# Expert stages of a two-layer attention and mixture-of-experts kernel: up and gate weights become the stationary operand

## The chip, the core and the metric

The kernel runs on one core of a Trainium2 chip. The core has a matrix engine (PE, TensorE; PEld in a profile is its weight load), a vector engine (DVE), a scalar engine (ACT), GpSimd (POOL) and a queue engine (SP). They run beside each other and wait for each other on semaphores. The metric is the device time of one execution in microseconds (us), lower is better.

A matmul on PE has two operands: the stationary one (128 x up to 128) is loaded into the array first, the moving one (128 x up to 512 columns) is then streamed through it, and the product goes to PSUM. The rows of the product belong to the columns of the stationary operand. With float32 operands the program's one matmul shows in the trace as two weight loads and two matmuls.

## The reference, cut to what matters

Two layers, each an attention and then a mixture of experts (the two expert stages here), on 8 x 256 tokens of width 128, in float32:

```python
x = x + _L0_xattn_ref(_layernorm(x), ctx_1024, ...)
x = x + _L0_ffn_ref(_layernorm(x), gate_w, w1, w2, w3)
x = x + _L1_xattn_ref(_layernorm(x), ctx_1024, ...)
x = x + _L1_ffn_ref(_layernorm(x), gate_kernel, w0, w1, wo)

# _L0_ffn_ref: every token goes to its two best of 8 experts (128 -> 512 -> 128)
h = jax.nn.silu(x @ w1[e].T) * (x @ w3[e].T)
out = out + w_tok[:, None] * (h @ w2[e].T)
# _L1_ffn_ref: the same shape, weights stored the other way round
```

## The kernel before

The tokens, each twice (once for each of its two experts), are sorted by expert into 39 tiles of at most 128 rows (`SLOTS = 39`). Which expert a tile belongs to is known only at run time: it stands in `expert_of`, which an engine reads into a register (`value_load`, a `TENSOR_LOAD` in the trace) to address the weights of all 8 experts, which lie in `w_exp` (up, gate and down weights: index 0, 1 and 2).

An expert stage (`ffn_*`, one for each layer) handles the 39 tiles in a software pipeline that is written out by hand, engine by engine, tile by tile:

- SP (`ffn_sync`, L1289) loads the rows of a tile from DRAM into `s_rows`, four buffers deep.
- PE (`ffn_tensor`) transposes the rows (L1380); ACT copies them to `s_rowsT` (L1343, two buffers).
- PE multiplies (L1388): the 128 transposed rows are stationary, and the 512 columns of the up weights, then of the gate weights, are moving. A row of the product is a token.
- ACT takes silu of the up product (L1355); DVE multiplies it with the gate product (L1536) into `s_hid`.
- PE transposes the four 128 x 128 pieces of `s_hid` (L1399), since the next product needs the hidden units on the partitions; ACT copies them to `s_hidT` (L1349).
- PE multiplies with the down weights (L1408), four matmuls with `s_hidT` pieces stationary that add up in one PSUM tile; DVE copies it to `s_out` (L1531).
- POOL scatters `s_out` to the tokens' places in DRAM by an indirect DMA (L1326), after DVE has worked out the places (L1543 to L1553).

PE's own order in an iteration t is: transpose rows t+1, up and gate of t, the register for t+1, transposes of the hidden rows of t-1, down of t-2. A stage begins and ends with a barrier of all engines or a wait on all scatters; the mixing of the results follows.

Of the kernel before, what the change touches and what calls it, by code (L numbers as in the profile page):

```python
# [22 lines left out]
P = 128  # L23
# [7 lines left out]
FC = F // P  # L31
# [138 lines left out]
def build(nc, a, out):  # L170

    L = [Layer(0), Layer(1)]
    with ExitStack() as ctx:
# [143 lines left out]
        s_hidT = sb("s_hidT", [P, 2, F])  # L317
# [923 lines left out]
        def ffn_sems(n):  # L1241
            names = ("expd route_step placed wt_done wt_copied rows_t rows_taken up_done act_done hid_done hid_t "
                     "hidT_taken down_done out_taken dest_step mixed stored").split()
# [16 lines left out]
        hidT_ps = ps[:, 4, :]  # L1260
# [51 lines left out]

        def ffn_gpsimd(pool, n):
            z = Z[n]

            def emit(blk):
                at, live = blk.at, blk.live
                for q in range(4):

                    t2 = lambda j: 4 * j + q - 2  # L1320
                    if live(t2, SLOTS):
                        pool.wait_ge(z["dest_step"], at(lambda j: 4 * (t2(j) + 1)))
                        pool.wait_ge(z["out_taken"], at(lambda j: t2(j) + 1))
                        apart(pool)
                        i = (q - 2) % 4
                        nc.gpsimd.indirect_dma_start(  # L1326
                            out=results, out_offset=bass.IndirectOffsetOnAxis(ap=s_place[:, i:i + 1], axis=0),
                            in_=s_out[:, q % 2, :], in_offset=None).then_inc(z["rows_out"][q % 2], 16)
            run_tiles(emit)
            for q in range(2):  # L1330
                pool.wait_ge(z["rows_out"][q], 16 * ((SLOTS + 1 - q) // 2))

        def ffn_scalar(act, n):
            z = Z[n]
            def emit(blk):
                at, live, some = blk.at, blk.live, blk.some
                for q in range(4):
                    t = lambda j: 4 * j + q + 1
                    if live(t, SLOTS):
                        act.wait_ge(z["rows_t"], at(lambda j: t(j) + 1))  # L1340
                        if some(t, 2):
                            act.wait_ge(z["up_done"], at(lambda j: t(j) - 1))
                        nc.scalar.copy(s_rowsT[:, (q + 1) % 2, :], rowsT_ps).then_inc(z["rows_taken"], 1)  # L1343
                    t1 = lambda j: 4 * j + q - 1
                    if live(t1, SLOTS):
                        act.wait_ge(z["hid_t"], at(lambda j: t1(j) + 1))
                        if some(t1, 2):
                            act.wait_ge(z["down_done"], at(lambda j: t1(j) - 1))
                        nc.scalar.copy(s_hidT[:, (q + 1) % 2, :], hidT_ps).then_inc(z["hidT_taken"], 1)  # L1349
                    t0 = lambda j: 4 * j + q  # L1350
                    if live(t0, SLOTS):
                        act.wait_ge(z["up_done"], at(lambda j: t0(j) + 1))
                        if some(t0, 2):
                            act.wait_ge(z["hid_done"], at(lambda j: t0(j) - 1))
                        nc.scalar.activation(s_act[:, q % 2, :], up_ps[q % 2], ACT.Silu).then_inc(z["act_done"], 1)  # L1355
            run_tiles(emit)

            act.wait_ge(z["route_step"], EXP_AT[n])
            if n == 0:
                nc.scalar.activation(exps[:], below[:], ACT.Exp, scale=-1.0).then_inc(z["expd"], 1)  # L1360
            else:
                nc.scalar.activation(exp_2[:], below_2[:], ACT.Exp, scale=-1.0).then_inc(z["expd"], 1)

        def ffn_tensor(pe, n):
# [5 lines left out]
            def expert(t):  # L1370

                return bass.ds(pe.value_load(expert_of[0:1, t:t + 1], min_val=0, max_val=E - 1), 1)

            ids = {}
            for t in range(-1, SLOTS + 2):
# [6 lines left out]
                if 0 <= t < SLOTS:  # L1382
                    pe.wait_ge(z["rows_taken"], t + 1)
                    if t >= 2:
                        pe.wait_ge(z["act_done"], t - 1)
                        pe.wait_ge(z["hid_done"], t - 1)
# [4 lines left out]
                if t + 1 < SLOTS:  # L1391
                    ids[t + 1] = expert(t + 1)

                if 0 <= t - 1 < SLOTS:
                    pe.wait_ge(z["hid_done"], t)
                    if t >= 2:
                        pe.wait_ge(z["hidT_taken"], t - 1)
# [5 lines left out]
                if 0 <= t - 2 < SLOTS:  # L1403
                    pe.wait_ge(z["hidT_taken"], t - 1)
                    if t >= 4:
                        pe.wait_ge(z["out_taken"], t - 3)
                    for c in range(FC):
                        ins = nc.tensor.matmul(down_ps[t % 2], s_hidT[:, t % 2, c * P:(c + 1) * P],  # L1408
                                               w_exp[:, 2, ids[t - 2], c * P:(c + 1) * P].rearrange("p e f -> p (e f)"),
                                               start=(c == 0), stop=(c == FC - 1))  # L1410
                    ins.then_inc(z["down_done"], 1)
                    del ids[t - 2]
# [105 lines left out]
        def ffn_vector(dve, n):  # L1518
# [3 lines left out]
            def emit(blk):  # L1522
                at, live, some = blk.at, blk.live, blk.some
                for q in range(4):
                    t0 = lambda j: 4 * j + q
                    t2 = lambda j: 4 * j + q - 2
                    if live(t2, SLOTS):
                        dve.wait_ge(z["down_done"], at(lambda j: t2(j) + 1))
                        if some(t2, 2):
                            dve.wait_ge(z["rows_out"][q % 2], at(lambda j: 16 * (t2(j) // 2)))  # L1530
                        nc.vector.tensor_copy(s_out[:, q % 2, :], down_ps[q % 2]).then_inc(z["out_taken"], 1)  # L1531
                    if live(t0, SLOTS):
                        dve.wait_ge(z["act_done"], at(lambda j: t0(j) + 1))
                        if some(t0, 2):
                            dve.wait_ge(z["hid_t"], at(lambda j: t0(j) - 1))
                        nc.vector.tensor_tensor(s_hid[:, q % 2, :], gate_ps[q % 2], s_act[:, q % 2, :], ALU.mult  # L1536
                                                ).then_inc(z["hid_done"], 1)


                        number, mark = s_rows[:, q, D:D + 1], s_rows[:, q, D + 1:D + 2]  # L1540
                        dest, tile = s_dest[:, q:q + 1], bass.ds(at(t0), 1)
                        dve.wait_ge(z["rows_in"][q], at(lambda j: 16 * (t0(j) // 4 + 1)))
                        nc.vector.tensor_tensor(dest, mark, tile_mark[:, tile], ALU.not_equal).then_inc(z["dest_step"], 1)  # L1543
                        dve.wait_ge(z["dest_step"], at(lambda j: 4 * t0(j) + 1))
                        nc.vector.scalar_tensor_tensor(out=dest, in0=dest, scalar=float(TOK), in1=number,
                                                       op0=ALU.mult, op1=ALU.add).then_inc(z["dest_step"], 1)
                        dve.wait_ge(z["dest_step"], at(lambda j: 4 * t0(j) + 2))
                        nc.vector.tensor_tensor(dest, dest, row_used[:, tile], ALU.mult).then_inc(z["dest_step"], 1)
                        dve.wait_ge(z["dest_step"], at(lambda j: 4 * t0(j) + 3))
                        if some(t0, 4):  # L1550

                            dve.wait_ge(z["rows_out"][q % 2], at(lambda j: 16 * (t0(j) // 2 - 1)))
                        nc.vector.tensor_tensor(s_place[:, q:q + 1], dest, row_spare[:, tile], ALU.add  # L1553
                                                ).then_inc(z["dest_step"], 1)
            run_tiles(emit)
# [93 lines left out]
```

## Time and profile before

| What | Value |
|---|---|
| median of 3 runs | 1165.12 us (1163.18 to 1165.52) |
| the profiled execution: its time, its span | 1164.04 us, 1162.4 us |
| PE, DVE, ACT, POOL busy, share of the span | 87%, 68%, 53%, 37% |
| first expert stage, first up product to last copy of a down product | 552.5 to 679.2 us |
| second expert stage, the same | 1017.4 to 1143.7 us |
| a tile of an expert stage, start to start on PE | 3.16 us |

Busy time is a share of the whole span, over four stages with different limits. The expert stages are read from the timeline and from windows inside them. The duration of a matmul in a row includes its way through the array; the next one starts before it ends, so what a group of matmuls costs is the distance from its first start to the start of the group behind it. In "idle before", the arrow names what ended the wait.

### The profile page before, as it was taken

The numbers are of one execution on the slowest core, as the hardware profiler recorded it, in microseconds if no ns is written. First come the engines' busy times: TensorE is split into PE (matmuls) and PEld (weight loads), VectorE is DVE, ScalarE is ACT, GpSimd is POOL, SyncE is SP. The second block draws the span as 40 slices with busy tenths as digits, with TensorE's granted clock in tenths as the row PEclk, the third lists the DMA queues.
The fourth block names the chain that finished last, engine by engine and source line by source line (L and its number), as shares of the span: only waits on it lengthen the run. The fifth ranks groups of instructions, "written<-read, shape, count | busy, mean of one in ns | idle before, by whom it ended". The sixth has DMA issues, their size and how long they took to land.

```text
span 1162.4 us, 24846 instructions
## 1 busy us (share of the span) xinstructions
PE 1008.2 (87%) x7545; PEld 535.3 (46%) x7545; DVE 788.9 (68%) x2056; ACT 615.0 (53%) x897; POOL 433.6 (37%) x769
## 2 busy tenths in 40 slices
PE   3799999999999999983999945899999997199993
PEld 1144444444444444452666622444444444066662
DVE  4878778888888888824544437778878884544445
ACT  1167766667666767672433321476665665043341
POOL 5254544343434444224123322333445533413321
PEclk9799999999999999996999975899999999599997
DMA  3365452424242424111111133333444310111114
GB/s 88 58 171 129 99 146 39 96 39 95 39 95 41 89 48 88 27 48 60 38 42 43 42 95 57 51 54 66 92 115 105 88 31 11 32 38 42 43 44 120
DMA packets 82683, 79.77 MB, mean 69 GB/s; under 512 B 10552, under 2 KB 74560, under 8 KB 82592
## 3 DMA queue, kind: packets, MB, share of 16 engines
q1 hardware_dynamic: 71184, 45.48, 20.4%
q0 software_dynamic: 11408, 33.15, 9.9%
q8 instruction: 48, 0.79, 0.3%
q14 instruction: 43, 0.35, 0.1%
HBM read 28.09 MB, written 21.60 MB: 43 GB/s over the span
## 4 chain that ended last, share of the span: by engine, by line
PE 73%; DVE 11%; issue 4%; DMA 3%; POOL 3%; ACT 2%; SPq 2%; POOLq 1%; DVEq 0%; ACTq 0%
PE ps L724 15%; PE ps L755 15%; PE ps L738 13%; PE ps L1388 11%; PE ps L1408 6%; DVE row_max L943 5%; PE ps L1399 3%; PE ps L648 2%; DMA stack<-max_rows 1%; POOLq L1563 1%; DVE xn L1008 1%; PE ps L657 1%; PE ps L654 1%; DVE x_all L572 1%; PE ps L1380 1%
## 5 line engine op out<-in xcount | busy, mean ns | idle before, releaser
L943 DVE TENSOR_REDUCE row_max<-ps 128x1 f32<-128x512 f32 x768 | 501.0, 685 | 125.2 <-PE ps L738 119.2
L780 ACT ACTIVATE probs<-ps 128x1024 f32<-128x1024 f32 x384 | 393.0, 1024 | 184.6 <-PE ps L724 183.0
L738 PE MATMUL ps<-stack 96*128 96x512 bf16 x768 | 256.9, 401 | 45.2 <-DVE row_max L943 28.4
L755 PE MATMUL ps<-probs,vpad 128*32 128x256 f32 x3072 | 248.8, 392 | 0.4 <-ACT outT L773 0.3
L724 PE MATMUL ps<-stack 128*128 128x256 bf16 x1536 | 238.2, 278 | 4.0 <-DMA stack<-max_rows 4.0
L724 PEld LDWEIGHTS ps<-stack 128*128 128x128 bf16 x1536 | 120.5, 98 | 173.1 <-issue 121.1
L1388 PE MATMUL ps<-w_exp,s_rowsT 128*128 x312 | 149.5, 603 | 0.0
L1326 POOL DMA_INDIRECT results<-s_out,s_place x78 | 74.5, 955 | 199.6 <-DVE s_dest L1543 153.8
L738 PEld LDWEIGHTS ps<-stack 96*128 96x128 bf16 x768 | 76.0, 99 | 131.2 <-DVE row_max L943 103.1
L1349 ACT COPY s_hidT<-ps 128x512 f32<-128x512 f32 x78 | 45.6, 585 | 144.9 <-PE ps L1399 144.9
L755 PEld LDWEIGHTS ps<-probs,vpad 128*32 128x32 f32 x3072 | 63.6, 108 | 96.5 <-issue 66.7
L1531 DVE COPY s_out<-ps 128x128 f32<-128x128 f32 x78 | 22.7, 292 | 119.4 <-PE ps L1408 119.4
L1408 PE MATMUL ps<-w_exp,s_hidT 128*128 x624 | 82.4, 275 | 0.0
L1230 POOL DMA_INDIRECT rows_in<-t_rows,t_pos x64 | 63.7, 995 | 49.9 <-DVE t_pos L920 34.0
L1408 PEld LDWEIGHTS ps<-w_exp,s_hidT 128*128 128x128 f32 x624 | 75.8, 192 | 0.1
L1388 PEld LDWEIGHTS ps<-w_exp,s_rowsT 128*128 128x128 f32 x312 | 54.2, 194 | 39.2 <-issue 39.2
L1399 PEld LDWEIGHTS ps<-ident,s_hid 128*128 128x128 f32 x312 | 38.7, 141 | 43.2 <-DVE s_hid L1536 22.4
L1536 DVE TENSOR_TENSOR s_hid<-ps,s_act 128x512 f32<-128x512 f32 x78 | 54.0, 692 | 5.4 <-ACT s_act L1355 5.3
L1133 POOL CAST max_parts<-row_max 128x16 bf16<-128x16 f32 x48 | 9.5, 197 | 125.6 <-DVE row_max L943 125.6
L1380 PE MATMUL ps<-ident,s_rows 128*128 128x128 f32 x78 | 22.0, 282 | 31.1 <-DMA s_rows<-rows_in 31.1
L1399 PE MATMUL ps<-ident,s_hid 128*128 128x128 f32 x312 | 47.0, 273 | 2.2 <-DVE s_hid L1536 2.0
L1355 ACT ACTIVATE s_act<-ps 128x512 f32<-128x512 f32 x78 | 47.1, 604 | 3.0 <-PE ps L1388 3.0
(199 smaller groups left out, 1012.6 us busy)
## 6 DMA issues: line engine op xcount, KB each, us to landing
stack<-parts SPq DMA_DIRECT2D x192, 64.0 KB
rows_in<-zero_rows POOLq DMA_DIRECT2D x21, 520.0 KB, 5.4
w_exp<-in_L_ffn_w_dram POOLq DMA_DIRECT2D x40, 256.0 KB
stack<-parts SPq DMA_DIRECT2D x96, 96.0 KB
stack<-parts SPq DMA_DIRECT2D x192, 32.0 KB
s_rows<-rows_in SPq DMA_DIRECT2D x78, 65.0 KB, 1.8
ctx_sb<-in_ctx_dram SPq DMA_DIRECT2D x16, 256.0 KB, 3.1
w_exp<-results SPq DMA_DIRECT2D x32, 128.0 KB, 2.9
```

The costliest lines, as they stand in the source:

```text
L724: ins = nc.tensor.matmul(score[s % 2][:, i, :], stack[:, slot, 4 * pp + i, kt * P:(kt + 1) * P], stack[:, slot, 4 * pp + i, NK:KQ], start= ...
L738: nc.tensor.matmul(maxs[t], stack[0:MROW, slot, s % 8, NK + t * P:NK + (t + 1) * P], stack[0:MROW, slot, s % 8, 0:NK], start=True, stop=Tr ...
L755: ins = nc.tensor.matmul(oacc[32 * i:32 * i + 32, f, :], vpad[:, f, pp, kt, i, :], probs[:, sp_ % 4, i, :], start=(sp_ % UNIT == 0), stop= ...
L780: nc.scalar.activation(probs[:, s % 4], score[s % 2], ACT.Exp, scale=SCALE).then_inc(z["exp_done"], 1)
L943: nc.vector.tensor_reduce(row_max[:, c2, t, s % 8:s % 8 + 1], maxs[t], axis=AX.X, op=ALU.max, negate=True).then_inc(z["mx_taken"], 1)
L1230: nc.gpsimd.indirect_dma_start(out=rows_in, out_offset=bass.IndirectOffsetOnAxis(ap=t_pos[:, k, t:t + 1], axis=0), in_=t_rows[:, par, t, : ...
L1326: nc.gpsimd.indirect_dma_start(out=results, out_offset=bass.IndirectOffsetOnAxis(ap=s_place[:, i:i + 1], axis=0), in_=s_out[:, q % 2, :], ...
L1355: nc.scalar.activation(s_act[:, q % 2, :], up_ps[q % 2], ACT.Silu).then_inc(z["act_done"], 1)
L1388: ins = nc.tensor.matmul(dst, s_rowsT[:, t % 2, :], w_exp[:, k, ids[t], :].rearrange("p e f -> p (e f)"), start=True, stop=True)
L1399: ins = nc.tensor.transpose(hidT_ps[:, c * P:(c + 1) * P], s_hid[:, (t - 1) % 2, c * P:(c + 1) * P], ident[:])
L1408: ins = nc.tensor.matmul(down_ps[t % 2], s_hidT[:, t % 2, c * P:(c + 1) * P], w_exp[:, 2, ids[t - 2], c * P:(c + 1) * P].rearrange("p e f ...
L1536: nc.vector.tensor_tensor(s_hid[:, q % 2, :], gate_ps[q % 2], s_act[:, q % 2, :], ALU.mult).then_inc(z["hid_done"], 1)
```

## The change

In both expert stages the roles of the operands of the up and gate products are exchanged. The weights are now stationary, in four pieces of 128 columns each, and the transposed rows are moving (128 columns). The product comes out with the hidden units on the partitions and the tokens along the row, which is what the down product takes as its stationary operand. The transposes of `s_hid` (L1399), the copy to `s_hidT` (L1349) and the tile `s_hidT` are gone, and the down product of a tile follows one iteration after its up product in place of two.

A stationary operand is not addressed by a register here: the up and the gate weights of each tile are first copied from `w_exp` to fixed buffers `s_w` (two deep, in the memory of the attention's `probs`), the up weights by ACT, the gate weights by POOL, a tile ahead. So ACT and POOL read the expert's number for every tile too. Up and gate have semaphores of their own (`up_w`, `gate_w`, `up_done`, `gate_done`). DVE works out a tile's places ahead of its product, not behind it.

```diff
-        s_hidT = sb("s_hidT", [P, 2, F])
+        s_w = probs[:, 0:2].rearrange("p b (k i) n -> p b k (i n)", k=2)
...
         def ffn_gpsimd(pool, n):
...
+            def gate_weights(t):
+                e = expert(pool, t)
+                if t >= 2:
+                    pool.wait_ge(z["gate_done"], t - 1)
+                nc.gpsimd.tensor_copy(s_w[:, t % 2, 1, :], w_exp[:, 1, e, :].rearrange("p e f -> p (e f)")
+                                      ).then_inc(z["gate_w"], 1)
+            gate_weights(0)
+            for t in range(SLOTS + 1):
+                if t + 1 < SLOTS:
+                    gate_weights(t + 1)
+                if t >= 1:
+                    pool.wait_ge(z["dest_step"], 4 * t)
+                    pool.wait_ge(z["out_taken"], t)
...
         def ffn_scalar(act, n):
...
-                        nc.scalar.copy(s_hidT[:, (q + 1) % 2, :], hidT_ps).then_inc(z["hidT_taken"], 1)
...
+            def rows_and_weights(t):
+                e = expert(act, t)
+                act.wait_ge(z["rows_t"], t + 1)
+                if t >= 2:
+                    act.wait_ge(z["gate_done"], t - 1)
+                nc.scalar.copy(s_rowsT[:, t % 2, :], rowsT_ps).then_inc(z["rows_taken"], 1)
+                nc.scalar.copy(s_w[:, t % 2, 0, :], w_exp[:, 0, e, :].rearrange("p e f -> p (e f)")).then_inc(z["up_w"], 1)
...
         def ffn_tensor(pe, n):
...
-                    for k, dst in ((0, up_ps[t % 2]), (1, gate_ps[t % 2])):
-                        ins = nc.tensor.matmul(dst, s_rowsT[:, t % 2, :],
-                                               w_exp[:, k, ids[t], :].rearrange("p e f -> p (e f)"), start=True, stop=True)
-                    ins.then_inc(z["up_done"], 1)
...
+                    for k, dst, weights, free, done in ((0, up_ps[t % 2], "up_w", "act_done", "up_done"),
+                                                        (1, gate_ps[t % 2], "gate_w", "hid_done", "gate_done")):
+                        pe.wait_ge(z[weights], t + 1)
...
+                        for c in range(FC):
+                            ins = nc.tensor.matmul(dst[:, c * P:(c + 1) * P], s_w[:, t % 2, k, c * P:(c + 1) * P],
+                                                   s_rowsT[:, t % 2, :], start=True, stop=True)
+                        ins.then_inc(z[done], 1)
+                    ids[t] = expert(pe, t)
...
-                        ins = nc.tensor.transpose(hidT_ps[:, c * P:(c + 1) * P],
-                                                  s_hid[:, (t - 1) % 2, c * P:(c + 1) * P], ident[:])
-                    ins.then_inc(z["hid_t"], 1)
...
+                        ins = nc.tensor.matmul(down_ps[(t - 1) % 2], s_hid[:, (t - 1) % 2, c * P:(c + 1) * P],
+                                               w_exp[:, 2, ids[t - 1], c * P:(c + 1) * P].rearrange("p e f -> p (e f)"),
+                                               start=(c == 0), stop=(c == FC - 1))
```

On PE, one iteration in the first expert stage before (ISA is a register instruction; what stands in brackets are the semaphores waited for; the down product goes on with three more ISA and matmul pairs):

```order
L1380 MATMUL ps<-ident,s_rows 128x128 [waits f_rows_taken0,f_rows_in0_0]
L1388 ISA [waits f_hid_done0,f_act_done0,f_rows_taken0]
L1388 MATMUL ps<-w_exp,s_rowsT 128x512
L1388 ISA
L1388 MATMUL ps<-w_exp,s_rowsT 128x512
L1372 TENSOR_LOAD expert_of
L1372 ISA x2
L1399 MATMUL ps<-ident,s_hid 128x128 [waits f_hidT_taken0,f_hid_done0]
L1399 MATMUL ps<-ident,s_hid 128x128 x3
L1408 ISA [waits f_out_taken0,f_hidT_taken0]
L1408 MATMUL ps<-w_exp,s_hidT 128x128
```

And the same place after (`probs` is the memory of `s_w`; the first name behind the arrow is the moving operand, and the down product goes on as before):

```order
L1385 MATMUL ps<-ident,s_rows 128x128 [waits f_rows_taken0,f_rows_in0_0]
L1395 MATMUL ps<-s_rowsT,probs 128x128 [waits f_act_done0,f_up_w0,f_rows_taken0]
L1395 MATMUL ps<-s_rowsT,probs 128x128 x3
L1395 MATMUL ps<-s_rowsT,probs 128x128 [waits f_hid_done0,f_gate_w0]
L1395 MATMUL ps<-s_rowsT,probs 128x128 x3
L1314 TENSOR_LOAD expert_of
L1314 ISA x2
L1405 ISA [waits f_out_taken0,f_hid_done0]
L1405 MATMUL ps<-w_exp,s_hid 128x128
```

Two matmuls of 512 columns became eight of 128, the four transposes left, and the register load now stands between the gate and the down product.

On POOL a stage before is a plain row of 39 scatters. After, in the middle of the first stage, two tiles read:

```order
L1326 COPY probs<-w_exp 128x512
L1338 DMA results<-s_out,s_place 9088x128 [waits f_dest_step0,f_out_taken0]
L1314 TENSOR_LOAD expert_of
L1314 ISA x2
L1326 ISA [waits f_gate_done0]
L1326 COPY probs<-w_exp 128x512
L1338 DMA results<-s_out,s_place 9088x128 [waits f_dest_step0,f_out_taken0]
```

Between two scatters there now stand a register load, a wait for PE's gate product and a copy of 128 x 512 numbers.

## Rows read from the trace of the kernel before

**Rows 1.** The page, part 4: chain of work that ended last, by line.

```profile
PE ps L724 15%; PE ps L755 15%; PE ps L738 13%; PE ps L1388 11%; PE ps L1408 6%; DVE row_max L943 5%; PE ps L1399 3%; PE ps L648 2%; DMA stack<-max_rows 1%; POOLq L1563 1%; DVE xn L1008 1%; PE ps L657 1%; PE ps L654 1%; DVE x_all L572 1%; PE ps L1380 1%
```

**Rows 2.** Windows in both expert stages: window, length, busy by engine, clock, DMA.

```profile
600.00:672.00 72.00, 72.00 (x390) 49.13 (x389) 33.19 (x137) 28.56 (x68) 22.02 (x23) 1.00 0.16 42
...
1020.40:1136.50 116.10, 116.03 (x622) 78.57 (x621) 53.74 (x220) 46.96 (x112) 33.34 (x35) 1.00 0.15 41
```

**Rows 3.** Timeline of PE, one tile: start us, us, engine, line, operation.

```profile
602.54 0.27 PE L1380 MATMUL ps<-ident,s_rows 128*128 128x128 f32 x1
602.65 1.88 PE L1388 MATMUL ps<-w_exp,s_rowsT 128*128 x4
604.37 0.60 PE L1399 MATMUL ps<-ident,s_hid 128*128 128x128 f32 x4
604.81 1.06 PE L1408 MATMUL ps<-w_exp,s_hidT 128*128 x8
605.70 0.27 PE L1380 MATMUL ps<-ident,s_rows 128*128 128x128 f32 x1
```

**Rows 4.** Groups by line, 560 to 670 us: count, busy us, mean ns, idle before.

```profile
L1408 PE MATMUL ps<-w_exp,s_hidT 128*128 x280 | 37.0, 275 | 0.0
L1408 PEld LDWEIGHTS ps<-w_exp,s_hidT 128*128 128x128 f32 x280 | 34.0, 192 | 0.0
```

**Rows 5.** Timeline of the other engines in the next tile; idle time before in brackets.

```profile
605.01 0.58 ACT L1349 COPY s_hidT<-ps 128x512 f32<-128x512 f32 x1 [1.89 <-PE ps L1399]
605.49 0.60 ACT L1355 ACTIVATE s_act<-ps 128x512 f32<-128x512 f32 x1
...
605.90 0.29 DVE L1531 COPY s_out<-ps 128x128 f32<-128x128 f32 x1 [1.59 <-PE ps L1408]
606.01 0.27 ACT L1343 COPY s_rowsT<-ps 128x128 f32<-128x128 f32 x1
606.13 0.69 DVE L1536 TENSOR_TENSOR s_hid<-ps,s_act 128x512 f32<-128x512 f32 x1
...
606.98 0.96 POOL L1326 DMA_INDIRECT results<-s_out,s_place  x1 [2.20 <-DVE s_dest L1543]
```

**Rows 6.** POOL in the attention, by line: count, duration ns min/median/max, starts, shape.

```profile
L1074 POOL CAST parts<-rest_k x24: 609/609/636, 19.1 to 908.4; 128x512 bf16<-128x512 f32 x24
...
L1071 POOL TENSOR_TENSOR rest_k<-rest_k,parts x24: 1145/1154/1175, 17.7 to 907.1; 128x512 f32<-128x512 f32 x24
L1071 POOL TENSOR_TENSOR rest_q<-rest_q,parts x24: 662/668/828, 21.0 to 914.7; 128x256 f32<-128x256 f32 x24
```

**Rows 7.** Register loads on SP and PE, by line: duration ns, first and last start.

```profile
L1288 SPq TENSOR_LOAD <-block_of x78: 262/268/493, 548.2 to 1129.0; - x78
...
L1289 SPq DMA_DIRECT2D s_rows<-rows_in x78: 332/333/367, 549.2 to 1129.7; - x78
...
L1372 PEldq TENSOR_LOAD <-expert_of x78: 296/304/493, 551.1 to 1132.7; - x78
```

**Rows 8.** Timeline of POOL, the last four scatters ahead of the second stage.

```profile
1003.80 0.96 POOL L1230 DMA_INDIRECT rows_in<-t_rows,t_pos  x1 [2.75 <-DVE t_pos L920]
...
1007.59 0.95 POOL L1230 DMA_INDIRECT rows_in<-t_rows,t_pos  x1 [0.30 <-issue]
```

**Rows 9.** Chain of work, the barrier's DRAIN in POOL's queue there: start, us.

```profile
1005.01 8.18 POOLq L1563
```

**Rows 10.** The stage's scatter L1326: time from issue to landing.

```profile
DMA to landing us min/median/max: 2.2/2.2/4.0
```

**Rows 11.** Timeline, begin of the first expert stage.

```profile
551.63 0.27 ACT L1343 COPY s_rowsT<-ps 128x128 f32<-128x128 f32 x1 [19.02 <-PE ps L1380]
...
552.49 3.45 PE L1388 MATMUL ps<-w_exp,s_rowsT 128*128 x4
```

**Rows 12.** Timeline of PE, end of the first expert stage.

```profile
676.25 0.66 PE L1399 MATMUL ps<-ident,s_hid 128*128 128x128 f32 x4 [1.01 <-DVE s_hid L1536]
676.74 2.08 PE L1408 MATMUL ps<-w_exp,s_hidT 128*128 x16
```

More of the change, by code:

```diff
@@ L1311, in ffn_sync, with expert @@
                 sp.wait_ge(z["stored"], 16 * B // 2)
+        def expert(eng, t):
+            return bass.ds(eng.value_load(expert_of[0:1, t:t + 1], min_val=0, max_val=E - 1), 1)
         def ffn_gpsimd(pool, n):
             z = Z[n]
[L1316 to L1329, printed above, removed]
+            pool.wait_ge(w_exp_in, 16 * W_EXP_DMAS[n])
+            pool.wait_ge(z["placed"], 2)
+            def gate_weights(t):
[11 more added lines that the diff above has]
+                    pool.wait_ge(z["out_taken"], t)
+                    apart(pool)
+                    i = (t - 1) % 4
+                    nc.gpsimd.indirect_dma_start(
+                        out=results, out_offset=bass.IndirectOffsetOnAxis(ap=s_place[:, i:i + 1], axis=0),
+                        in_=s_out[:, (t - 1) % 2, :], in_offset=None).then_inc(z["rows_out"][(t - 1) % 2], 16)
             for q in range(2):
@@ L1334, in ffn_scalar @@
             z = Z[n]
[L1335 to L1348, printed above, removed]
-                        nc.scalar.copy(s_hidT[:, (q + 1) % 2, :], hidT_ps).then_inc(z["hidT_taken"], 1)
[L1350 to L1356, printed above, removed]
+            act.wait_ge(w_exp_in, 16 * W_EXP_DMAS[n])
+            act.wait_ge(z["placed"], 2)
+            def rows_and_weights(t):
[5 more added lines that the diff above has]
+                nc.scalar.copy(s_w[:, t % 2, 0, :], w_exp[:, 0, e, :].rearrange("p e f -> p (e f)")).then_inc(z["up_w"], 1)
+            rows_and_weights(0)
+            for t in range(SLOTS):
+                if t + 1 < SLOTS:
+                    rows_and_weights(t + 1)
+                act.wait_ge(z["up_done"], t + 1)
+                if t >= 2:
+                    act.wait_ge(z["hid_done"], t - 1)
+                nc.scalar.activation(s_act[:, t % 2, :], up_ps[t % 2], ACT.Silu).then_inc(z["act_done"], 1)
             act.wait_ge(z["route_step"], EXP_AT[n])
@@ L1368, in ffn_tensor @@
             pe.wait_ge(z["placed"], 2)
-            def expert(t):
-                return bass.ds(pe.value_load(expert_of[0:1, t:t + 1], min_val=0, max_val=E - 1), 1)
             ids = {}
-            for t in range(-1, SLOTS + 2):
+            for t in range(-1, SLOTS + 1):
                 if t + 1 < SLOTS:
@@ L1520, in ffn_vector @@
             route(dve, n, 1)
[L1522 to L1554, printed above, removed]
@@ L1555, in ffn_vector @@
-            run_tiles(emit)
+            for t in range(SLOTS + 1):
+                if t < SLOTS:
+                    q = t % 4
+                    number, mark = s_rows[:, q, D:D + 1], s_rows[:, q, D + 1:D + 2]
+                    dest, tile = s_dest[:, q:q + 1], slice(t, t + 1)
+                    dve.wait_ge(z["rows_in"][q], 16 * (t // 4 + 1))
+                    nc.vector.tensor_tensor(dest, mark, tile_mark[:, tile], ALU.not_equal).then_inc(z["dest_step"], 1)
+                    dve.wait_ge(z["dest_step"], 4 * t + 1)
+                    nc.vector.scalar_tensor_tensor(out=dest, in0=dest, scalar=float(TOK), in1=number,
+                                                   op0=ALU.mult, op1=ALU.add).then_inc(z["dest_step"], 1)
+                    dve.wait_ge(z["dest_step"], 4 * t + 2)
+                    nc.vector.tensor_tensor(dest, dest, row_used[:, tile], ALU.mult).then_inc(z["dest_step"], 1)
+                    dve.wait_ge(z["dest_step"], 4 * t + 3)
+                    if t >= 4:
+                        dve.wait_ge(z["rows_out"][q % 2], 16 * (t // 2 - 1))
+                    nc.vector.tensor_tensor(s_place[:, q:q + 1], dest, row_spare[:, tile], ALU.add
+                                            ).then_inc(z["dest_step"], 1)
+                    dve.wait_ge(z["act_done"], t + 1)
+                    dve.wait_ge(z["gate_done"], t + 1)
+                    if t >= 2:
+                        dve.wait_ge(z["down_done"], t - 1)
+                    nc.vector.tensor_tensor(s_hid[:, t % 2, :], gate_ps[t % 2], s_act[:, t % 2, :], ALU.mult
+                                            ).then_inc(z["hid_done"], 1)
+                if t >= 1:
+                    dve.wait_ge(z["down_done"], t)
+                    if t >= 3:
+                        dve.wait_ge(z["rows_out"][(t - 1) % 2], 16 * ((t - 1) // 2))
+                    nc.vector.tensor_copy(s_out[:, (t - 1) % 2, :], down_ps[(t - 1) % 2]).then_inc(z["out_taken"], 1)
```

25 lines of the change are left out of this document (7 added, 18 removed).

## The prediction

> **What bounds the kernel now.** I read the chain of work that ended last first. Its largest shares are the attention's matmuls, which the change leaves alone; the expert stages follow with the up and gate products at 11%, the down products at 6% and the transposes of the hidden rows at 3% [rows 1]. The windows then say what an expert stage waits for: PE is busy for 72.0 of 72.0 us in the middle of the first and 116.0 of 116.1 us in the second, at a granted clock of 1.00, the higher of its two levels (2.4 GHz); ACT and POOL are busy for less than half of that [rows 2]. So an expert stage lasts as long as PE's work, and PE's list of work for one tile is the price list.
>
> That list stands in the timeline of PE [rows 3], where the distances from start to start count: transpose of the rows 0.11 us (602.54 to 602.65), up and gate 1.72 (to 604.37), transposes of the hidden rows 0.44 (to 604.81), down 0.89 (to 605.70); 3.16 us in all, 39 times in each of two stages. No gap lies between the groups. Whatever leaves this list shortens the stage by its full length, as long as nothing else becomes later than PE.
>
> **Part 1: the transposes go, the products are cut into pieces.** Gone: 0.44 us a tile. Up and gate become 8 matmuls with a 128-column stationary and a 128-column moving operand in float32. This is the shape of the down product, of which four take 0.89 us with their weight loads [rows 3], so eight take 1.78, 0.06 more than now. The weight load alone lasts 192 ns a time [rows 4], yet eight loads and eight matmuls fit into 0.89 us, that is 0.11 us a pair: the load lies under the matmul before it. A tile then costs PE 0.11 + 1.78 + 0.89 = 2.78 us, 0.38 less. Over 39 tiles: 14.8 us a stage.
>
> The Trainium skill, page "TensorE: Matmul & The Clock Gate", section "Part 3: Packing small matmuls — row/col tiling", says that a weight load overlaps running matmuls only where it goes to another row group of the array, and it speaks against this change, which has 16 loads for 4. The down product's full-array pairs at 0.11 us with loads of 192 ns [rows 4] don't agree with it in this kernel; by the rule the change would lose, which is rival 3.
>
> **Part 2: ACT's new work.** Gone: the copy to s_hidT, 0.58 us. New: a copy of 128x512 from SBUF. No row shows this one; the nearest is the copy that goes (0.58 us, same size, from PSUM), so I take 0.6 us. With the rows' copy 0.27 and silu 0.60 [rows 5], ACT has 1.5 us of work in 2.78. The copies follow the rows' transpose at the beginning of an iteration and are wanted at the beginning of the next, about 1.5 us after they end; that cover hides them, and the expert's register load (0.7 us from the load to the instruction behind it on SP, 1129.0 to 1129.7 [rows 7]) falls into the same gap. Silu is queued behind the weight copy and may start up to 0.1 us later than the up product allows; its reader, s_hid, waits for gate anyway, 0.9 us later. Cost on the path: 0.
>
> **Part 3: POOL's new work, the only loop that comes close.** POOL now has scatter, register load, copy, in that order, and the copy for tile t+2 is queued behind the scatter of t-1. The scatter waits for the down product of t-1, and PE's gate product of t+2 waits for the copy. From the rows: down starts at 604.81 [rows 3], its copy to s_out at 605.90, the scatter at 606.98 for 0.96 us [rows 5], so the scatter ends 3.13 us after the down product began. The copy I price as POOL's cast of 128x512, 0.61 us, one input; the upper bound is the two-input operation of this size, 1.15 us [rows 6]. I add 0.15 us for hand-overs (an estimate; s_out follows its matmuls and the next engine by 0.05 to 0.2 us). On PE a late copy holds up gate (0.89 us by its matmuls), and since the register load now stands between gate and down, down can't be issued before that load's 0.7 us is over: 0.9 to 1.3 us from the copy to the next down product. Sum: 3.13 + 0.61 + 0.15 + 1.3 = 5.2 us at most, and this loop spans two tiles, for which PE needs 5.56. PE stays the later one by 0.4 us.
>
> This rests on POOL's register load being hidden under the scatter. For that speaks that POOL's queue runs ahead of its work: the barrier's DRAIN began at 1005.01 [rows 9], when the first of the last four scatters had just finished and three were still to start, the last at 1007.59 [rows 8]. No row shows a register load on POOL. If it is not hidden, the loop grows by 0.7 us; if the copy costs 1.15, by 0.54. Neither can bring a gain. I take neither, since the queue's and the cast's rows are the nearest, and keep both for the range.
>
> A small two-input DVE operation can hold POOL up: POOL's 128x256 operation takes 662 to 828 ns [rows 6], a spread of 0.16 us. The Trainium skill, page "SBUF — State Buffer", section "Who interferes with whom", has DVE and GpSimd exclude each other where a DVE instruction reads two SBUF operands; the four s_dest steps would be such. By it a copy could be late by up to 0.6 us where all four fall on it, and the sum would be some 5 us higher; by the rows, 0.16 us inside a slack of 0.4, nothing.
>
> **Part 4: PE's issue and the other queues.** PE loses two register instructions a tile and gains two program matmuls; in the trace that makes 25 pairs of load and matmul for 17, and the down product's pairs come one every 0.11 us with a register instruction for every second one [rows 3, 4]. With s_hid finished an iteration ahead, PE's waits are met early, as now. DVE keeps its work; s_out now stands behind s_hid, which ends before down does. SP's loads run four tiles ahead. Cost: 0, covered by those slacks of 1 us and more.
>
> **Part 5: begin and end of a stage.** At the begin, PE's first product additionally waits for ACT's weight copy: the rows' copy ends at 551.90 and up starts at 552.49 [rows 11], so a copy of 0.6 us adds 0 to 0.2 us. The first product runs at about half the speed (3.45 us there [rows 11], 1.88 later [rows 3]), and its 0.06 us more counts double. Together I take 0.3 us of loss. At the end, PE now stands idle for 1.01 us until the last s_hid is there, then transposes, then does the last two down products, which wait for ACT's copy [rows 12]. After, s_hid (0.69 us, with 0.3 us of hand-overs) is nearly covered by the down product before it (0.89). Gain 0.9 us.
>
> **Sum.** 14.8 + 0.9 - 0.3 = 15.4 us a stage, 30.8 in both. The profiled execution took 1164.04 us (span 1162.4 and 1.6 around it), which gives 1133.2. The median shown is 1165.12, 1.1 above it: 1134.3. I forecast that.
>
> **Rivals.** *1. POOL becomes the pace.* With the copy at 1.15 us the loop is 5.74 us, 2.87 a tile: 0.09 x 76 = 7 us later, 1141. With the register load after the scatter it is 5.9, 2.95 a tile: 13 us later, 1147. With both 6.4, 3.2 a tile, and nothing is left: about 1165. For it: three new things in POOL's row and a slack of only 0.4 us. Against: rows 6, 8 and 9.
>
> *2. Slower: POOL's register load waits until the scatter ahead of it has landed.* The DRAIN does something like it: 8.18 us, to 1013.19, 5.6 us after the last scatter started [rows 8, 9]. With the usual landing of 2.2 us [rows 10] after the scatter's start at 2.17, the loop is 2.17 + 2.2 + 0.7 + 0.61 + 0.15 + 1.3 = 7.1 us, 3.57 a tile against 3.16 now: 0.41 x 76 = 31 us slower, less 1.2 at begin and end: 1195. It decides from a loop of 6.3 us, 1.1 above my sum. For it: nothing of the kind has run on POOL here. Against: PE's loads run under its matmuls, with PE busy throughout [rows 2, 7].
>
> *3. The new weight loads are not hidden.* If a pair takes a load's 192 ns, up and gate take 3.07 us and a tile 1.29 more: 100 us later than forecast, 1234. Against: rows 4. This is the page's rule of part 1.
>
> *4. No change:* several of rival 1's costs add up to the gain.
>
> **How the numbers follow.** Forecast 0.80 (1130 to 1139, the half clock at the begin and the hand-overs being good for a few us either way), rival 1 0.09 (1139 to 1155), no change 0.04, rival 2 0.06, rival 3 0.01. The range reaches over rival 1's single costs, 1130 to 1147. Faster by over 0.2% (about what a measurement of this kernel can tell from no change, 2.3 us): 0.80 + 0.09 = 0.89. Same 0.04. Slower 0.07.
>
> **What would show it.** Right: in the middle of a stage PE busy without gaps, 2.78 us from one row transpose to the next, up and gate 1.78, ACT's and POOL's copies 0.6 each, POOL's copy right behind its scatter. POOL's loop as the bound: idle time of PE ahead of the gate or the down products, ended by POOL's copy. Rival 2: POOL's copy starting more than 2 us after the scatter. Rival 3: up and gate at 3 us without idle time. The forecast is wrong if a tile takes 2.9 us or more, or if the begin or the end of a stage costs more than 2 us beyond what is counted here.

## The result and the profile after

The changed kernel takes 1134.03 us (median of 4 runs, 1133.55 to 1135.56), beside 1164.15 us for the kernel before on the same chip (4 runs, 1163.1 to 1165.52). The ratio is 0.973, with a 95% interval of 0.971 to 0.975: 30 us faster. The profiled execution took 1134.37 us, its span 1132.8 us.

**PE still sets the pace of a stage, with a shorter list.** The windows of the kernel after, over the middle of both expert stages (columns: window, length, then busy us and count of PE, PEld, DVE, ACT and POOL, the granted clock, DMA share, GB/s), answer to [rows 2]:

```profile
600.00:655.00 55.00, 55.00 (x495) 55.00 (x494) 29.86 (x117) 27.03 (x59) 31.77 (x40) 1.00 0.18 49
1050.00:1110.00 60.00, 60.00 (x540) 60.00 (x540) 32.53 (x127) 29.58 (x64) 34.97 (x44) 1.00 0.17 46
```

PE has no idle time in either window. POOL's load has nearly doubled (from 0.31 to 0.58 of the time, 600 to 655 us in both kernels), ACT's has risen from 0.39 to 0.49. The timeline of the kernel after, one tile and a little more, answers to [rows 3] and [rows 5] (start us, length us, engine, line, operation; in brackets the idle time before it and what ended that):

```profile
601.02 1.06 PE L1405 MATMUL ps<-w_exp,s_hid 128*128 x8
601.37 0.62 POOL L1326 COPY probs<-w_exp 128x512 f32 x1
601.91 0.27 PE L1385 MATMUL ps<-ident,s_rows 128*128 128x128 f32 x1
602.02 1.95 PE L1395 MATMUL ps<-s_rowsT,probs 128*128 128x128 f32 x16
...
602.22 0.27 ACT L1355 COPY s_rowsT<-ps 128x128 f32<-128x128 f32 x1 [1.30 <-PE ps L1385]
...
602.38 0.62 ACT L1356 COPY probs<-w_exp 128x512 f32 x1
...
603.11 0.60 ACT L1365 ACTIVATE s_act<-ps 128x512 f32<-128x512 f32 x1
...
603.18 0.97 POOL L1338 DMA_INDIRECT results<-s_out,s_place  x1 [1.20 <-issue]
603.81 1.06 PE L1405 MATMUL ps<-w_exp,s_hid 128*128 x8
...
604.15 0.63 POOL L1326 COPY probs<-w_exp 128x512 f32 x1
604.70 0.27 PE L1385 MATMUL ps<-ident,s_rows 128*128 128x128 f32 x1
```

(The tile named probs holds the fixed buffers of the weights.) From start to start: transpose of the rows 0.11 (601.91 to 602.02), up and gate 1.79 (to 603.81), down 0.89 (to 604.70), together 2.79 us. Over the 34 tiles between the fifth and the last transpose of the rows the distance is 2.789 us in each stage, where it was 3.158. POOL's copy starts the moment its scatter ends (603.18 + 0.97 = 604.15), and its 0.62 us is finished at 604.78, while the gate product that reads it starts at 604.81 + 0.89 = 605.70.

The groups of the new product's line (columns: count, then duration in ns, min/median/max, and the first and last start) and of the register loads answer to [rows 4] and [rows 7]:

```profile
L1395 PEld LDWEIGHTS ps<-s_rowsT,probs x1248: 190/192/337, 553.1 to 1111.8; 128*128 128x128 f32 x179
L1395 PE MATMUL ps<-s_rowsT,probs x1248: 274/275/554, 553.1 to 1111.9; 128*128 128x128 f32 x179
...
L1314 POOLq TENSOR_LOAD <-expert_of x78: 281/288/507, 548.9 to 1108.4; - x78
```

**A whole stage.** From the first DVE instruction behind the barrier to the start of the last copy to s_out, stage 1 took 130.69 us before (548.17 to 678.86) and takes 115.77 now (548.79 to 664.56); stage 2 took 130.21 (1013.22 to 1143.43) and takes 115.52 (998.75 to 1114.27). That is 14.92 and 14.69, together the 29.6 us by which the spans differ (1162.4 and 1132.8).

### The profile page after: what moved, and what is told of

Same layout as the page of the kernel before. It is cut to its first block, busy times and chain, and to the rows that moved or that the text cites. A ratio compares the mean times of both kernels' runs of the same rounds, so it can differ in the third digit from the quotient of the medians.

```text
span 1132.8 us, 26572 instructions
## 1 busy us (share of the span) xinstructions
PE 981.8 (87%) x8169; PEld 586.3 (52%) x8169; DVE 793.9 (70%) x2056; ACT 623.1 (55%) x897; POOL 483.6 (43%) x847
## 4 chain that ended last, share of the span: by engine, by line
PE 73%; DVE 12%; issue 5%; DMA 3%; POOL 3%; SPq 2%; POOLq 1%; ACT 1%; DVEq 0%; ACTq 0%
PE ps L724 16%; PE ps L755 16%; PE ps L738 14%; PE ps L1395 12%; PE ps L1405 6%; DVE row_max L943 4%; PE ps L648 2%; DMA stack<-max_rows 1%; DVE xn L1008 1%; POOLq L1555 1%; PE ps L657 1%; PE ps L654 1%; SPq L1296 1%; POOL rows_in L1230 1%; PE ps L1385 1%
## 5 line engine op out<-in xcount | busy, mean ns | idle before, releaser
L738 PE MATMUL ps<-stack 96*128 96x512 bf16 x768 | 260.3, 405 | 43.2 <-DVE row_max L943 26.5
L1395 PE MATMUL ps<-s_rowsT,probs 128*128 128x128 f32 x1248 | 156.0, 279 | 0.0
L1395 PEld LDWEIGHTS ps<-s_rowsT,probs 128*128 128x128 f32 x1248 | 149.2, 196 | 0.4 <-issue 0.4
L1355 ACT COPY s_rowsT<-ps 128x128 f32<-128x128 f32 x78 | 20.7, 265 | 137.8 <-PE ps L1385 137.8
L1405 PE MATMUL ps<-w_exp,s_hid 128*128 x624 | 82.7, 275 | 0.4 <-DVE s_hid L1541 0.3
L1405 PEld LDWEIGHTS ps<-w_exp,s_hid 128*128 128x128 f32 x624 | 75.9, 192 | 0.9 <-issue 0.9
L1326 POOL COPY probs<-w_exp 128x512 f32 x78 | 48.7, 625 | 22.6 <-PE ps L1395 11.8
L1356 ACT COPY probs<-w_exp 128x512 f32 x78 | 48.5, 622 | 0.1
L1071 POOL TENSOR_TENSOR rest_q<-rest_q,parts 128x256 f32<-128x256 f32 x24 | 16.0, 667 | 71.1 <-ACT rest_q L816 70.9
```

Source lines behind the costliest of these rows:

```text
L738: nc.tensor.matmul(maxs[t], stack[0:MROW, slot, s % 8, NK + t * P:NK + (t + 1) * P], stack[0:MROW, slot, s % 8, 0:NK], start=True, stop=Tr ...
L1326: nc.gpsimd.tensor_copy(s_w[:, t % 2, 1, :], w_exp[:, 1, e, :].rearrange("p e f -> p (e f)")).then_inc(z["gate_w"], 1)
L1356: nc.scalar.copy(s_w[:, t % 2, 0, :], w_exp[:, 0, e, :].rearrange("p e f -> p (e f)")).then_inc(z["up_w"], 1)
L1395: ins = nc.tensor.matmul(dst[:, c * P:(c + 1) * P], s_w[:, t % 2, k, c * P:(c + 1) * P], s_rowsT[:, t % 2, :], start=True, stop=True)
L1405: ins = nc.tensor.matmul(down_ps[(t - 1) % 2], s_hid[:, (t - 1) % 2, c * P:(c + 1) * P], w_exp[:, 2, ids[t - 1], c * P:(c + 1) * P].rearra ...
```

## Experiments

Every kernel below is an edit of the changed one. Line numbers in their profiles stand up to 4 higher than in the kernel after.

**Does PE's list set the pace?** Four transposes of s_hid go back onto PE for each tile; nothing reads what they write.

```
+ for c in range(FC):
+     nc.tensor.transpose(ps[:, 4, c * P:(c + 1) * P], s_hid[:, (t - 1) % 2, c * P:(c + 1) * P], ident[:])
...
  for c in range(FC):
      ins = nc.tensor.matmul(down_ps[(t - 1) % 2], ...
```

> The changed kernel with four transposes of s_hid put back on PE ahead of each down product (their result is not read). If PE's list of work paces an expert stage, a tile takes 2.79 + 0.44 = 3.23 us and the kernel 78 x 0.44 = 34 us longer, about 1168. If something beside PE paces it (POOL's loop, or PE's issue of more and smaller matmuls), part of the 34 us is hidden and the kernel stays under 1160.

Measured: 1168.16 us (1166.62 to 1169.19), ratio to before 1.0028 (1.0016 to 1.0039). The timeline of PE in this kernel:

```profile
599.93 1.95 PE L1395 MATMUL ps<-s_rowsT,probs 128*128 128x128 f32 x16
...
601.72 0.60 PE L1403 MATMUL ps<-ident,s_hid 128*128 128x128 f32 x4
...
602.15 1.06 PE L1407 MATMUL ps<-w_exp,s_hid 128*128 x8
...
603.04 0.27 PE L1385 MATMUL ps<-ident,s_rows 128*128 128x128 f32 x1
```

The transposes stand in the row with their 0.43 us (601.72 to 602.15), and the tile takes 3.226 us, 0.437 more than without them. The whole gain of 30 us is gone, and the kernel is 3 us slower than the one before, which took 1165.48 us in these rounds. ACT's and POOL's copies, the split products and the new order of POOL are all still there, so none of these brought the gain: it is the 0.44 us a tile that left PE's list, less the split's cost.

**Are the two weight copies hidden?** Both copy one column instead of 512.

```
- nc.gpsimd.tensor_copy(s_w[:, t % 2, 1, :], w_exp[:, 1, e, :] ...
+ nc.gpsimd.tensor_copy(s_w[:, t % 2, 1, 0:1], w_exp[:, 1, e, 0:1] ...
- nc.scalar.copy(s_w[:, t % 2, 0, :], w_exp[:, 0, e, :] ...
+ nc.scalar.copy(s_w[:, t % 2, 0, 0:1], w_exp[:, 0, e, 0:1] ...
```

> The changed kernel with ACT and POOL copying one column of the weights in place of 512, so that the products are of other weights; waits and register loads stay. If the copies are hidden under PE's work, the time is within 2 us of the changed kernel, 1132 to 1135, nothing but the begin of a stage getting shorter (first product up to 0.5 us earlier). If they cost something on the path in the middle of a stage, it falls by more than 3 us, and a tile takes less than 2.79 us. If POOL's copies hold up DVE's operations with two SBUF operands, DVE's row_limit step that took 0.69 us (0.24 before the change) is back at 0.24.

Measured: 1134.35 us (1133.01 to 1135.85), ratio 0.9731. ACT is busy 18.81 us instead of 27.03 in the window from 600 to 655, POOL 23.24 instead of 31.77, and the tile still takes 2.789 us. In the middle of a stage both copies cost nothing.

**How much room has POOL's loop?** One more copy of 128x512 for each tile on POOL, into a buffer that nothing reads, and in a second kernel two more.

```
+ for i in range(1):        # range(2) in the second kernel
+     nc.gpsimd.tensor_copy(s_dump[:, t % 2, i, :], w_exp[:, 1, e, :].rearrange("p e f -> p (e f)"))
  nc.gpsimd.tensor_copy(s_w[:, t % 2, 1, :], w_exp[:, 1, e, :] ...
```

> The changed kernel with one more copy of 128x512 by POOL ahead of each gate copy, into memory that nobody reads: 0.62 us more in POOL's loop. By the prediction's sum (5.2 us for two tiles, PE 5.57) the loop becomes 5.8 us, 2.91 a tile, about 9 us more: 1143. By the changed kernel's trace (3.75 us from the down product to the end of the copy, then about 0.96 to the next down product: 4.7) it becomes 5.3 us and is still hidden: 1133 to 1136.

> The changed kernel with two more copies of 128x512 by POOL ahead of each gate copy: 1.25 us more in POOL's loop. By the prediction's sum 6.45 us for two tiles, 3.22 a tile, about 33 us more: 1167. By the changed kernel's trace 5.95 us, 2.98 a tile, about 14 us more: 1148, with PE idle ahead of the gate or the down product. If POOL is not in any loop with PE, 1134.

Measured: 1135.33 us (1134.01 to 1135.84) with one, 1150.13 us (1148.28 to 1152.67) with two. With one more copy the tile still takes 2.789 us; with two it takes 2.973 in stage 1 and 2.980 in stage 2. What ended the weight loads' idle time in the second kernel (us in total, times), and PE's, POOL's and DVE's rows there in order of time:

```profile
L1398 PEld LDWEIGHTS ps<-s_rowsT,probs x1248: 186/192/338, 553.0 to 1127.4; 128*128 128x128 f32 x179
...
  POOL probs L1329: 5.5, 26
```

```profile
599.99 2.14 PE L1398 MATMUL ps<-s_rowsT,probs 128*128 128x128 f32 x16
...
600.30 0.62 POOL L1329 COPY probs<-w_exp 128x512 f32 x1
...
602.01 1.15 PE L1408 MATMUL ps<-w_exp,s_hid 128*128 x8
602.13 1.17 POOL L1328 COPY probs<-w_exp 128x512 f32 x2
...
603.24 0.61 POOL L1329 COPY probs<-w_exp 128x512 f32 x1
...
603.41 0.46 DVE L1528 TENSOR_TENSOR s_dest<-s_rows,tile_mark 128x1 f32<-128x1 f32 x1
...
604.28 0.97 POOL L1341 DMA_INDIRECT results<-s_out,s_place  x1 [0.43 <-issue]
```

PE now waits for POOL's last copy, which is rival 1 of the prediction: up and gate take 2.02 us (599.99 to 602.01) instead of 1.79. The view puts 5.5 us of waiting down to that copy; the rest of the 14 us by which the 76 tiles are longer shows in such distances only.

The room follows from it. Copies that stand behind each other overlap a little in the rows: the third starts 1.11 us behind the first (602.13 to 603.24), and the three end 1.72 us after the first began, where one takes 0.62. Two more copies thus add 1.10 us to POOL's loop. The loop of two tiles takes 2 x 2.976 = 5.95 us with them, so 5.95 - 1.10 = 4.85 us without, against PE's 5.58. The slack is some 0.7 us, not the 0.4 of the prediction; by the prediction's 5.2 the kernel with one more copy would have taken about 1140. That the expectation named 5.95 is in part luck: it priced the two copies at 1.25 us, and the way from the last copy to the next down product at 0.96, which took 1.05 (1.04 to 1.09 between 565 and 640 us).

**How much room has ACT?** Two more copies of the same size for each tile on ACT.

```
+ for i in range(2):
+     nc.scalar.copy(s_dump[:, t % 2, i, :], w_exp[:, 0, e, :].rearrange("p e f -> p (e f)"))
  nc.scalar.copy(s_w[:, t % 2, 0, :], w_exp[:, 0, e, :] ...
```

> The changed kernel with two more copies of 128x512 by ACT ahead of each up copy, into memory that nobody reads: 1.24 us more, so that ACT has 2.7 us of work in a tile of 2.79. If ACT's copies have the cover that the prediction named (up weights wanted 1.5 us after they are there, s_hid wanted 1.9 us after it is done), PE sees nothing: 1133 to 1137. If ACT is close to being the bound (its register load does not run under its work: 2.7 + 0.6 = 3.3 us), a tile takes 3.3 us and the kernel about 1172.

Measured: 1136.17 us (1135.88 to 1138.67), ratio 0.9753. In the windows of this kernel PE stays without a gap, with ACT at 45.58 of 55 us:

```profile
600.00:655.00 55.00, 55.00 (x496) 55.00 (x495) 28.02 (x117) 45.58 (x100) 31.76 (x40) 1.00 0.18 49
```

The tile takes 2.789 us. The 2 us more are at the begin of the stages, where nothing covers the copies (PE's first up product waits 0.86 us for ACT's copy in stage 1): stage 1 takes 117.50 us instead of 115.77, stage 2 116.11 instead of 115.52.

**What holds the begin of a stage?** In the kernel after, PE's first products run at half the clock (granted 0.50 from 552.40 to 556.00 us, the lower of its two levels, 1.2 GHz), and PE then waits for the first s_hid. The timeline of the kernel after, begin of stage 1:

```profile
549.91 1.31 POOL L1326 COPY probs<-w_exp 128x512 f32 x2 [5.07 <-issue]
...
550.57 0.69 DVE L1468 TENSOR_SCALAR row_limit<-row_limit,ends_at 128x39 f32<-128x39 f32 x1
...
553.09 3.75 PE L1395 MATMUL ps<-s_rowsT,probs 128*128 128x128 f32 x16
...
557.03 0.69 POOL L1326 COPY probs<-w_exp 128x512 f32 x1 [5.81 <-PE ps L1395]
...
557.27 0.45 DVE L1525 TENSOR_TENSOR s_dest<-s_rows,tile_mark 128x1 f32<-128x1 f32 x1
...
558.22 0.69 DVE L1541 TENSOR_TENSOR s_hid<-ps,s_act 128x512 f32<-128x512 f32 x1
...
559.08 1.15 PE L1405 MATMUL ps<-w_exp,s_hid 128*128 x8 [0.29 <-DVE s_hid L1541]
```

DVE has no idle time there from 548.79 on: the tile marks, then the steps for the shares of the experts (L1479 to L1494), and only then s_dest and s_hid. Two things can hold the begin, then: PE's clock and DVE's list. Four kernels take them apart: the kernel after again; 13 transposes of ident on PE right behind the barrier, for the clock; these together with DVE's share steps moved behind the tiles; and the share steps alone moved.

```
  pe.wait_ge(z["placed"], 2)
+ for _ in range(13):
+     nc.tensor.transpose(ps[:, 4, 0:P], ident[:], ident[:])
...
+ now[0] = 3
...
+ route(dve, n, 3)
  route(dve, n, 2)
```

> The changed kernel itself, for comparison in the same rounds: 1134.

> The changed kernel with 13 transposes of the identity on PE behind the barrier, in the 2.9 us in which PE waits for the first rows of a stage. The first up and gate product ran at the lower clock (3.54 us against 1.79). If the clock rises as long after PE's first work as it does now (4.4 to 5.7 us), it rises some 2.8 us earlier and each stage ends 1.0 to 1.5 us earlier: 2 to 3 us less, 1131 to 1132. If transposes do not count for the clock, nothing changes: 1134.

> As the one before, and DVE works out the tokens' shares behind the tile loop in place of ahead of it. In the first stage of the changed kernel PE waits 0.3 to 0.45 us for the first s_hid, which stands behind that work on DVE; behind the loop it falls into DVE's 11 us of idle time before the results are back. Expected: up to 0.5 us less than the run before, about 1131; more than the run before, if the share steps then end last, ahead of the mixing.

> DVE's share steps behind the tile loop, no dummy work. Theory: with the first products at half the clock PE is the later one at the begin of the first stage, and PE's idle time there for the first s_hid is 0.45 us: a gain of at most 0.5 us, within the measurement: 1133.5 to 1134.5. Rival: the share steps themselves set the begin of the stage, then 2 us less without any dummy work: 1132.

A last kernel takes the third of these (transposes and shares moved) and adds 48 more transposes of ident on PE ahead of each stage's barrier. The kernel after stands beside it once more.

```
+ def busy(pe):
+     for _ in range(48):
+         nc.tensor.transpose(ps[:, 4, 0:P], ident[:], ident[:])
...
  att_tensor(pe, L[0])
+ busy(pe)
  next_phase(pe, 0)
```

> As the kernel with 13 dummy transposes behind the barrier and the shares behind the tiles, with 48 more transposes of ident on PE ahead of each expert stage's barrier, where PE has nothing to do (from 537 to 548 us and from 985 to 999). Theory: with 13 the higher clock was there from the first products on in three of four stages profiled (not in the second stage of the kernel with the shares moved), so the work has to reach further back; then the first stage should be about 2.3 us and the second about 1.7 us shorter than after the change, about 1130.4 us, which five rounds can tell from 1134.4. Rival: the clock at the begin of a stage moves from execution to execution for other reasons, or the dummy work delays PE's barrier: 1133 to 1137 and the first products at 3.5 us in at least one stage.

> The changed kernel again, to stand beside the two others of this call: 1134.0 to 1134.5 us.

The times don't tell them apart, the traces do. Stage lengths are taken as above; the clock is the granted one over the 6 us from the first up product of the stage on.

| kernel | median us (lowest to highest) | stage 1 | stage 2 | clock, stage 1 | clock, stage 2 |
|---|---|---|---|---|---|
| after | 1134.03 (1133.55 to 1135.56) | 115.77 | 115.52 | 0.69 | 0.64 |
| after, second time | 1134.44 (1131.95 to 1135.33) | 116.20 | 115.76 | 0.53 | 0.59 |
| after, third time | 1134.75 (1133.11 to 1135.96) | 115.90 | 115.96 | 0.59 | 0.59 |
| 13 transposes | 1133.52 (1132.76 to 1135.64) | 115.78 | 113.77 | 1.00 | 1.00 |
| shares later | 1134.85 (1132.87 to 1136.55) | 115.12 | 115.73 | 0.71 | 0.61 |
| 13 transposes, shares later | 1134.77 (1131.67 to 1135.71) | 113.45 | 116.04 | 1.00 | 0.57 |
| 13 and 48 transposes, shares later | 1133.14 (1129.58 to 1138.39) | 113.48 | 113.38 | 1.00 | 1.00 |

Windows at the begin of a stage, of the kernel after and then of the one with all of it (granted clock 0.76 and 1.00 in stage 1, third number from the end):

```profile
552.00:562.00 10.00, 9.12 (x61) 8.65 (x61) 8.20 (x32) 6.21 (x12) 1.30 (x2) 0.76 0.13 34
```

```profile
552.00:562.00 10.00, 9.54 (x83) 9.38 (x84) 5.25 (x23) 7.22 (x15) 2.67 (x4) 1.00 0.16 42
1000.00:1008.00 8.00, 7.87 (x69) 7.80 (x70) 3.96 (x16) 5.45 (x11) 2.22 (x3) 1.00 0.16 39
```

With the 13 transposes alone, the first up and gate products of stage 1 take 1.86 us instead of 3.54 (553.10 to the next row transpose at 554.96), and the stage is not a bit shorter. The timeline of that kernel says why:

```profile
553.10 2.02 PE L1398 MATMUL ps<-s_rowsT,probs 128*128 128x128 f32 x16
...
558.12 0.69 DVE L1544 TENSOR_TENSOR s_hid<-ps,s_act 128x512 f32<-128x512 f32 x1
...
558.97 1.15 PE L1408 MATMUL ps<-w_exp,s_hid 128*128 x8 [1.95 <-DVE s_hid L1544]
```

PE spends all that it won waiting for DVE (1.95 us instead of 0.29). With the shares alone moved, the stage is 0.65 us shorter, little more than the 0.4 us by which the three executions of the kernel after differ; PE at half the clock holds it then, and DVE waits 3.4 us for its gate product. With both, 2.3 us shorter. In stage 2 the list of share steps is shorter (2.4 us instead of 4.5) and DVE is idle for 1.20 us ahead of the first s_hid of the kernel after; there the clock alone is worth 1.75 us (115.52 to 113.77). That two causes of nearly the same length stand beside each other at the begin of stage 1 is shown by the four kernels.

That the kernel as a whole becomes faster by it is not shown. The two stages of the last kernel are together 4.4 us shorter than after in the execution that was profiled (span 1128.0), but its five times reach from 1129.58 to 1138.39, and the stretch between the stages alone, which neither of the two kernels named next changes, takes from 331.8 us (after, second time) to 334.9 (13 transposes) in these traces. It also stays open why the same 13 transposes went with the higher clock at the begin of three of the four stages and not of the fourth (13 transposes, shares later, stage 2).

## Why the prediction was right, and where its terms were off

**The time.** 1134.3 was forecast, 1134.03 measured; that they are so close is luck, since two small errors cancel. The sum was made against the profiled execution and gave 1133.2 for it, and the profiled execution after took 1134.37: the change brought 29.7 us there, not 30.8. And the median of before was 1164.15 in the runs beside the kernel after, 1 us below the one added to the sum.

**Part 1, PE's list: right.** Forecast 2.78 us a tile, measured 2.789; up and gate 1.78 and 1.79. A pair of load and matmul takes 0.112 us with loads of 192 ns, now for 1248 pairs of the new line as well, so rival 3 is out, and these pairs do not agree with the rule of the Trainium skill's page "TensorE: Matmul & The Clock Gate", section "Part 3: Packing small matmuls — row/col tiling", that a load overlaps matmuls only in another row group. Before, a tile took 3.158 us, so a tile saves 0.369 and not the 0.38 that came out of the rounded distances: 14.4 us a stage, 0.4 less than forecast. This is the largest part of the 1.1 us.

**Part 2, ACT: right.** The copy takes 0.62 us (forecast 0.6). Silu starts 1.09 us behind the begin of the up product (602.02 to 603.11), and just as late with the thin copies, so the copy doesn't delay it; s_hid waits for gate. Two copies more still cost nothing in the middle of a stage.

**Part 3, POOL: the mechanism right, the sum too large.** The copy takes 0.62 us (forecast 0.61, [rows 6]), the register load is hidden: the copy starts at the end of its scatter, so nothing of the load's 0.29 us stands between them, and rival 2 is out. From the begin of a down product to the end of the copy that its scatter holds up the trace shows 604.78 - 601.02 = 3.76 us, the prediction's 3.13 + 0.61 + 0.15 = 3.89. The term that was mis-sized most is the last one, 1.3 us from the copy to the next down product. It let the register load between gate and down add up to 0.4 us to the gate product's 0.89. Where PE waits for POOL, in the kernel with two more copies, that way takes 1.05 us: the 0.89 and 0.16 for everything else, the register load included. So 3.76 + 1.05 = 4.8 us, as the kernel with two more copies gives it (4.85), not 5.2. This had no effect on the time, as any loop below 5.58 is hidden, but chance went to rival 1 that the rows did not warrant: with 4.85 us, neither 0.54 for a slower copy nor 0.7 for a register load that isn't hidden would have reached 5.58.

**The lock between DVE and POOL: right for the middle, missed at the begin.** The prediction weighed the rule of the Trainium skill's page "SBUF — State Buffer", section "Who interferes with whom", that DVE and GpSimd exclude each other where a DVE instruction reads two SBUF operands, and set it at nothing by the rows. (By its own sum, four such steps on one copy would cost about 9 us, (5.2 + 0.6 - 5.56) / 2 x 76, and not the 5 that it names.) In the middle of a stage that holds, because the copy (604.15 to 604.78) and the next s_dest step (605.11) don't meet; s_hid, which reads one operand from PSUM, does meet it (604.06 to 604.75) and keeps its 0.69 us. Where a step with two SBUF operands meets the copy, the runs bear the rule out: s_dest from 603.41 to 603.87 with POOL's copy to 603.85, in the kernel with two more copies. row_limit, which reads an array and one column of another, was held too: 0.69 us, to 551.26, with POOL's copies to 551.22, in the kernel after. With the thin copies row_limit takes 0.25 us:

```profile
L1468 DVE TENSOR_SCALAR row_limit<-row_limit,ends_at x2: 245/250/254, 550.2 to 1000.6; 128x39 f32<-128x39 f32 x2
```

It is DVE that is held here, and the prediction asked only what POOL would lose. In stage 1 it costs DVE 0.44 us at row_limit and 0.30 at the first s_dest, and DVE's list leads to the first s_hid. That it costs the stage anything is not shown: with the thin copies both delays are gone, PE doesn't wait for the first s_hid, and the stages take 115.81 and 115.90 us all the same, with PE at half the clock for its first products (granted 0.57 over 6 us in stage 1).

**Part 5, begin and end: right in size.** Forecast 0.3 us of loss at the begin; from the stage's length less its tiles and its end it is 0.5 in stage 1 (14.4 + 1.0 - 14.9) and 0.7 in stage 2 (14.4 + 1.0 - 14.7). The weight copy itself costs nothing: the first product starts 4.3 us behind the first DVE instruction of stage 1 in both kernels. The product at half the clock costs 0.26 us more than before (3.54 and 3.28), not 0.12, and PE waits for s_hid, as above. At the end, forecast 0.9 us: from the last row transpose to the last copy to s_out it took 9.99 us before and takes 6.87, of which 2.1 us are work that this stretch no longer holds (8.43 and 6.36 us by PE's list), so 1.0 is the end itself. Timeline of the kernel after, which answers to [rows 12]:

```profile
662.27 2.26 PE L1405 MATMUL ps<-w_exp,s_hid 128*128 x16
662.52 0.69 DVE L1541 TENSOR_TENSOR s_hid<-ps,s_act 128x512 f32<-128x512 f32 x1 [0.90 <-PE ps L1395]
...
664.56 0.29 DVE L1547 COPY s_out<-ps 128x128 f32<-128x128 f32 x1 [0.91 <-PE ps L1405]
```

The last s_hid (to 663.21) lies under the down product before it (662.27 to about 663.16); before, PE stood idle for 1.01 us there.

## What to carry to other kernels

Where an engine has no gap through a whole stage, its list of work from start to start is the price list, and what leaves it comes back in full; take the distance over many tiles, since two decimals of one tile are 0.4 us a stage. Work that moves to idle engines is free only as long as each loop it joins is shorter than the bound: write the loop down as a sum, and measure its room by adding work until the pace changes; take the length of that work from starts in the row where it stands, since copies behind each other cost less than their durations added up. Where two waits of nearly the same length end together, as at the begin of stage 1, taking away either one shows little or nothing, and only the trace, or both edits at once, shows that each was real.

## What the hardware showed that was not expected

- A DVE step of 128x1 that takes 0.15 us takes up to 0.46 us when it meets POOL's copy of 128x512; in the rows 557.27 and 603.41 above it ends within 0.02 us of that copy.
- POOL's copy of 128x512 in float32 from SBUF to SBUF takes 0.62 us, the same as ACT's (rows 601.37 and 602.38 above); three behind each other on POOL take 1.72 us.
- Matmuls of no use, issued where PE had nothing to do, went with the higher granted clock at the begin of a stage in five of six stages (1.00 over the 6 us from the first up product on, instead of 0.53 to 0.71), and the first products of 3.5 us then took 1.9.
